# The first part of building a shortened edge list, taken from whole rows of 1661 columns to pieces of 512 columns with words in PSUM banks

**Trace summary.** One profiled execution on the slowest core, in us unless ns is written; L12 is line 12 of the kernel. 1 busy time (PEld: TensorE's weight loads), 2 busy tenths in 40 slices (PEclk: granted clock), 3 DMA queues, 4 the chain that ended last, 5 costly groups with the idle time before them and its releaser, 6 DMA issues. The chain is left out here.

```text
span 10497.1 us, 139928 instructions
## 1 busy us (share of the span) xinstructions
PE 6940.5 (66%) x27547; PEld 5115.6 (49%) x27548; DVE 5879.7 (56%) x15415; ACT 1849.5 (18%) x4288; POOL 7695.0 (73%) x8100
## 2 busy tenths in 40 slices
PE   6777777756555666666666665666666656666665
PEld 4666666644334444345555554444444434444443
DVE  6777777774565444467777776333333334444444
ACT  2333333333333333311111111000000000000000
POOL 4777777757777777777777775777777767777776
PEclk8888888865555555577777776555555555555555
DMA  6555555543333333333333332222222222222222
GB/s 199 142 142 142 143 142 142 142 121 85 107 103 95 93 92 92 87 84 92 92 92 92 92 92 70 62 63 62 63 63 63 62 58 67 65 66 65 67 65 65
DMA packets 843592, 979.82 MB, mean 93 GB/s; under 512 B 364800, under 2 KB 607155, under 8 KB 843205
## 3 DMA queue, kind: packets, MB, share of 16 engines
q0 software_dynamic: 284416, 637.53, 22.8%
q1 hardware_dynamic: 490673, 300.57, 10.5%
q10 hardware_dynamic: 68116, 38.21, 1.2%
HBM read 886.29 MB, written 63.62 MB: 90 GB/s over the span
## 5 line engine op out<-in xcount | busy, mean ns | idle before, releaser
L444 POOL DMA_INDIRECT c_rows<-rows,idx x3152 | 2977.2, 945 | 1045.3 <-issue 901.3
L1462 PE MATMUL bank<-c_onehot,c_rows 128*128 128x128 f32 x6304 | 2473.5, 497 | 1398.4 <-DMA c_rows<-rows,idx 1237.9
L1422 DVE TENSOR_TENSOR acc<-acc,bank 128x128 f32 x4816 | 1390.0, 289 | 3329.9 <-PE bank L1462 2817.6
L1462 PEld LDWEIGHTS bank<-c_onehot,c_rows 128*128 128x128 f32 x6304 | 1578.4, 312 | 2301.0 <-DMA c_rows<-rows,idx 1775.0
L444 POOL DMA_INDIRECT kv<-kv_rows,idx x1664 | 1572.7, 945 | 630.2 <-issue 494.6
L444 POOL DMA_INDIRECT w_rows<-rows,idx x1664 | 1611.0, 968 | 517.0 <-issue 505.1
L444 POOL DMA_INDIRECT m_rows<-rows,idx x1576 | 1496.8, 950 | 508.5 <-issue 467.2
L1462 PE MATMUL bank<-w_onehot,w_scaled 128*128 128x128 f32 x3328 | 1266.3, 494 | 846.5 <-ACT w_scaled L1438 782.0
L1462 PEld LDWEIGHTS bank<-w_onehot,w_scaled 128*128 128x128 f32 x3328 | 824.6, 310 | 1290.6 <-ACT w_scaled L1438 1122.7
L1438 ACT ACTIVATE w_scaled<-w_rows,w_weight 128x128 f32<-128x128 f32 x1664 | 663.0, 401 | 1420.1 <-DMA w_rows<-rows,idx 1094.6
L1563 PE MATMUL bank<-ident,m_rows 128*128 128x128 f32 x1576 | 433.0, 328 | 595.1 <-DMA m_rows<-rows,idx 587.0
(11 more groups left out here) (275 smaller groups left out, 6882.5 us busy)
## 6 DMA issues: line engine op xcount, KB each, us to landing
rel_wide<-rel_flat SPq DMA_DIRECT2D x208, 256.0 KB
w_a<-in_attr SPq DMA_DIRECT2D x208, 256.0 KB
m_resets<-short_start_pos SPq DMA_DIRECT2D x197, 256.0 KB
c_rows<-rows,idx POOLq DMA_INDIRECT x3152, 2.5
kv<-kv_rows,idx POOLq DMA_INDIRECT x1664, 2.8
w_rows<-rows,idx POOLq DMA_INDIRECT x1664, 2.5
m_rows<-rows,idx POOLq DMA_INDIRECT x1576, 2.5
q_win<-q_rows SPq DMA_DIRECT2D x208, 64.0 KB
```

Source lines behind the costliest of these rows:

```text
L444: pool.indirect_dma_start(ring[:, slot, :], None, table, bass.IndirectOffsetOnAxis(ap=mem.idx[:, slot:slot + 1], axis=0)).then_inc(gathers ...
L1422: nc.vector.tensor_tensor(window, window, mem.bank[bank][:, k % 4 * P:(k % 4 + 1) * P], ALU.add).then_inc(added, 1)
L1462: nc.tensor.matmul(mem.bank[bank][:, k % 4 * P:(k % 4 + 1) * P], source, onehot[:, m % 2, k, :], start=True, stop=True).then_inc(sums_read ...
```

**Timings so far.**

- time, median of 3 runs (lowest to highest): 10502.97 us (10502.62 to 10503.15)
- profiled execution: time, span: 10498.87 us, 10497.1 us
- busy of the span: PE, DVE, ACT, POOL: 66%, 56%, 18%, 73%
- mean granted TensorE clock: 0.626
- gathers of the w_ layer: 1664, the first at 2326.4, the last at 4443.4 us
- list operations of the first part on VectorE: 2810.3 to about 3065 us

**Task.**

```python
def _L1_gnn_ref(x, edge_filter, weight, edge_src, edge_dst):
    scale = edge_filter.sum(axis=1, keepdims=True) * weight.sum(axis=1, keepdims=True)
    msg = x[edge_src] * scale
    out = jax.ops.segment_sum(msg, edge_dst, num_segments=x.shape[0])
    return out
...
x = _layernorm(x + _L0_gnn_ref(x, src, dst, ...), axis=-1)
x = _layernorm(x + _L1_gnn_ref(x, edge_attr_8, edge_attr_64, src, dst), axis=-1)
x = _layernorm(x + _L2_gnn_ref(x, L2_gnn_W, L2_gnn_b, src, dst), axis=-1)
x = _layernorm(x + _L3_gnn_ref(x, edge_index, L3_gnn_W1, L3_gnn_b1, L3_gnn_W2, L3_gnn_b2), axis=-1)
```

**Patch.** The first part works on five pieces of at most 512 columns, which start 384 columns apart (the overlap holds the 127 columns that a kept edge may move). Each piece takes 49 operations, three to a step, each behind a wait for the one before. The targets as floats, the flags of a broken rule and the packed words lie in banks 5 and 7; the other operands are SBUF buffers, of which k, a and m are used at their first 512 columns for every piece. The list takes 136 steps for 72, so 64 more steps of the layer are unrolled, for all engines that run this pass; the second part and what follows keep their operations at later steps.

```diff
+    KEEP, OPS = 384, 21 + 4 * SHIFT_BITS
+    PIECES, STEPS = -(-ROOM // KEEP), -(-OPS // 3)
+    DONE = 1 + OPS * PIECES
-    FIRST, SECOND, MARKS = 16, 49, 55
-    steps = 72
+    FIRST, SECOND, MARKS = 16, 112, 118
+    steps = 136
...
+    def compact(self, piece, op):
+
+        dve, bank = self.nc.vector, self.mem.bank
+        start = self.KEEP * piece
+        n, out = min(512, ROW - start), min(self.KEEP, ROOM - start)
+        t, x, f = (buf[:, start:start + n] for buf in (self.t, self.x, self.f))
+        k, a, m = (buf[:, 0:n] for buf in (self.k, self.a, self.m))
+        ps_t, ps_wrong = bank[5][:, 0:n], bank[7][:, 0:n]
+        ps_word = bank[7][:, 0:512].bitcast(I32)
+        word, new = ps_word[:, 0:n], slice(start, start + out)
+        owned = self.KEEP if piece < self.PIECES - 1 else n
+        if op == 0:
+            return dve.tensor_copy(ps_t, t)
+        if op == 1:
+            return dve.tensor_tensor(k, ps_t, x, ALU.is_equal)
+        if op == 2:
+            return dve.tensor_tensor(ps_wrong, ps_t, f, ALU.not_equal)
+        if op == 3:
+            return dve.scalar_tensor_tensor(ps_wrong, k, 0.0, ps_wrong, ALU.is_equal, ALU.mult)
+        if op == 4:
+            return dve.tensor_tensor(m, x, ps_t, ALU.subtract)
+        if op == 5:
+            return dve.scalar_tensor_tensor(ps_wrong, m, 1.0, ps_wrong, ALU.is_gt, ALU.add)
+        if op == 6:
+            return dve.tensor_scalar(a, ps_t, self.first[:, 0:1], None, ALU.subtract)
+        if op == 7:
+            return dve.scalar_tensor_tensor(ps_wrong, a, float(1 << SHIFT_BITS), ps_wrong, ALU.is_ge, ALU.add)
+        if op == 8:
+            return dve.scalar_tensor_tensor(ps_wrong, t, float(N), ps_wrong, ALU.is_lt, ALU.mult)
+        if op == 9:
+            return dve.scalar_tensor_tensor(k, ps_t, float(N), k, ALU.is_lt, ALU.mult)
+        if op == 10:
+            return dve.tensor_reduce(self.wrong_of[:, piece:piece + 1], ps_wrong[:, 0:owned], AX.X, ALU.max)
+        if op == 11:
+            return dve.tensor_reduce(self.kept_of[:, piece:piece + 1], k[:, 0:owned], AX.X, ALU.add)
+        if op == 12:
+            return dve.tensor_scalar(word, f, 1.0, None, ALU.add)
+        if op == 13:
+            return dve.scalar_tensor_tensor(word, a, float(PAD), word, ALU.mult, ALU.add)
+        if op == 14:
+            return dve.tensor_tensor(word, word, k, ALU.mult)
+        if op < 15 + 4 * SHIFT_BITS:
+            bit, part = divmod(op - 15, 4)
+            shift = min(1 << bit, n)
+            if part == 0:
+                return dve.tensor_scalar(m, word, 14 + bit, 1, ALU.logical_shift_right, ALU.bitwise_and)
+            if part == 1:
+                return dve.tensor_tensor(a, word, m, ALU.mult)
+            if part == 2:
+                return dve.tensor_tensor(word, word, a, ALU.subtract)
+            return dve.tensor_tensor(ps_word[:, 0:n - shift], ps_word[:, 0:n - shift], self.a[:, shift:n], ALU.add)
+        a, m, ps_empty = self.a[:, 0:out], self.m[:, 0:out], bank[5][:, 0:out]
+        if op == self.OPS - 6:
+            return dve.tensor_scalar(a, ps_word[:, 0:out], PAD - 1, None, ALU.bitwise_and)
+        if op == self.OPS - 5:
+            return dve.tensor_scalar(m, ps_word[:, 0:out], 14, None, ALU.logical_shift_right)
+        if op == self.OPS - 4:
+            return dve.tensor_scalar(ps_empty, a, 0.0, None, ALU.is_equal)
+        if op == self.OPS - 3:
+            return dve.scalar_tensor_tensor(self.s[:, new], ps_empty, self.last_src[:, 0:1], a, ALU.mult, ALU.add)
+        if op == self.OPS - 2:
+            return dve.scalar_tensor_tensor(self.b[:, new], ps_empty, self.last_dst[:, 0:1], m, ALU.mult, ALU.add)
+        return dve.tensor_scalar(self.b[:, new], self.b[:, new], self.first[:, 0:1], None, ALU.add)
+
     def vector(self, u):
         nc, mem, dve = self.nc, self.mem, self.nc.vector
-        row, room = slice(0, ROW), slice(0, ROOM)
-        t, x, k, a, b, m, f, s, g = (buf[:, row] for buf in (self.t, self.x, self.k, self.a, self.b, self.m, self.f, self.s, self.g))
-        first_of_row = self.t[:, 0:1].to_broadcast([P, ROW])
         q = u - self.FIRST
         if u == 2:
             dve.wait_ge(self.tiles_loaded, 16)
@@ -1199,65 +1264,21 @@
         if q == 0:
             dve.wait_ge(self.rows_loaded, 32)
             dve.wait_ge(self.src_loaded, 16)
-            nc.vector.tensor_tensor(k, t, x, ALU.is_equal).then_inc(self.changed, 1)
-            nc.vector.tensor_tensor(b, f, t, ALU.not_equal).then_inc(self.changed, 1)
...
             nc.vector.tensor_copy(self.first[:, :], self.t[:, 0:1])
             nc.vector.tensor_scalar(self.last_src[:, :], self.f[:, ROW - 1:ROW], 1.0, None, ALU.add)
             nc.vector.scalar_tensor_tensor(self.last_dst[:, :], self.t[:, ROW - 1:ROW], float(PAD), self.t[:, 0:1],
                                            ALU.add, ALU.subtract).then_inc(self.changed, 1)
-            dve.wait_ge(self.changed, 13)
+        if 1 <= q < 1 + self.PIECES * self.STEPS:
+            for op in range(3 * ((q - 1) % self.STEPS), min(3 * ((q - 1) % self.STEPS) + 3, self.OPS)):
+                dve.wait_ge(self.changed, 1 + self.OPS * ((q - 1) // self.STEPS) + op)
+                self.compact((q - 1) // self.STEPS, op).then_inc(self.changed, 1)
+        if q == 1 + self.PIECES * self.STEPS:
+            dve.wait_ge(self.changed, 1 + self.OPS * self.PIECES)
+            nc.vector.tensor_reduce(self.kept[:, :], self.kept_of[:, :], AX.X, ALU.add).then_inc(self.counted, 1)
+            nc.vector.tensor_reduce(self.wrong[:, 0:1], self.wrong_of[:, :], AX.X, ALU.max)
+            dve.wait_ge(self.counted, 1)
             nc.vector.tensor_scalar(self.wrong[:, 1:2], self.kept[:, :], float(ROOM), None, ALU.is_gt)
-            nc.vector.tensor_scalar(self.wrong[0:1, 3:4], self.first[0:1, :], 0.0, None, ALU.not_equal).then_inc(self.changed, 1)
...
-            nc.vector.tensor_scalar(self.b[:, room], self.b[:, room], self.first[:, 0:1], None, ALU.add).then_inc(self.changed, 1)
+            nc.vector.tensor_scalar(self.wrong[0:1, 3:4], self.first[0:1, :], 0.0, None, ALU.not_equal).then_inc(self.counted, 1)
         k, a, m, t, s = (buf[:, :] for buf in (self.k, self.a, self.m, self.t, self.s))
```

More of the change, by code:

```diff
@@ L1118, in __init__ @@
         self.wrong, self.total = sb("wrong", [P, 4], FP), sb("total", [1, 1], FP)
+        self.wrong_of, self.kept_of, self.counted = sb("wrong_of", [P, self.PIECES], FP), sb("kept_of", [P, self.PIECES], FP), sem("counted")
         self.pair_end, self.uncovered = (sb(n, [1, SHORT_CHECKED], FP) for n in ("pair_end", "uncovered"))
@@ L1157, in sync @@
             sp.dma_start(self.f[:, 0:ROW], self.src_rows).then_inc(self.src_loaded, 16)
-        if u == 44:
-            sp.wait_ge(self.changed, 48)
+        if u == 107:
+            sp.wait_ge(self.changed, 1 + self.OPS * self.PIECES)
             sp.dma_start(self.short_src_rows, self.s[:, 0:ROOM]).then_inc(self.rows_stored, 16)
             sp.dma_start(self.short_dst_rows, self.b[:, 0:ROOM]).then_inc(self.rows_stored, 16)
-        if u == 45:
+        if u == 108:
             sp.wait_ge(self.rows_stored, 32)
@@ L1166, in sync @@
                 sp.dma_start(by_tile(out[:, :]), edges).then_inc(self.lists_loaded, 16)
-        if u == 59:
+        if u == 122:
             sp.wait_ge(self.marks_ready, 1)
@@ L1171, in sync @@
             sp.dma_start(mem.short_start_pos.rearrange("o (j p e) -> p (o j) e", p=P, e=P), by_tile(self.starts[:, :])).then_inc(self.marks_stored, 16)
-        if u == 60:
+        if u == 123:
             sp.wait_ge(self.marks_stored, 32)
             sp.dma_start(mem.short.base[:, :], mem.short_base_row).then_inc(self.base_loaded, 16)
-        if u == 71:
+        if u == 134:
             sp.wait_ge(self.flipped_read, 16)
@@ L1230, in vector @@
                                            ALU.add, ALU.subtract).then_inc(self.changed, 1)
-            dve.wait_ge(self.changed, 13)
-            nc.vector.tensor_scalar(self.wrong[:, 1:2], self.kept[:, :], float(ROOM), None, ALU.is_gt)
-            nc.vector.tensor_scalar(self.wrong[0:1, 3:4], self.first[0:1, :], 0.0, None, ALU.not_equal).then_inc(self.changed, 1)
[L1234 to L1259, removed]
-            nc.vector.tensor_scalar(self.b[:, room], self.b[:, room], self.first[:, 0:1], None, ALU.add).then_inc(self.changed, 1)
+        if 1 <= q < 1 + self.PIECES * self.STEPS:
+            for op in range(3 * ((q - 1) % self.STEPS), min(3 * ((q - 1) % self.STEPS) + 3, self.OPS)):
+                dve.wait_ge(self.changed, 1 + self.OPS * ((q - 1) // self.STEPS) + op)
+                self.compact((q - 1) // self.STEPS, op).then_inc(self.changed, 1)
@@ L1269, in vector @@
         if v == 1:
-            dve.wait_ge(self.changed, 50)
+            dve.wait_ge(self.changed, self.DONE + 2)
             nc.vector.tensor_scalar(m, self.b[:, :], PAD - 1, None, ALU.bitwise_and).then_inc(self.changed, 1)
@@ L1273, in vector @@
         if v == 2:
```

(24 more changed lines are left out.)

**Outcome.** About level: a run takes 0.33% less time than it did.

| | before | changed |
|---|---|---|
| time, median of 7 runs | 10502.97 us (10502.58 to 10503.45) | 10467.38 us (10464.07 to 10486.06) |
| ratio, 95% interval | | 0.9967 (0.9958 to 0.9977) |
| span of the profiled execution | 10497.1 us | 10484.3 us |
| gathers of the w_ layer, first to last start | 2117.0 us | 2087.6 us |

The changed kernel is 35.6 us faster.

The account below looks back on a forecast made before the run. GpSimd's gathers were taken to set the layer's pace: 32.1 us of stalls go, 1 to 2 us stay, a gain of about 30 us. Forecast 10,473 us, from 10,464 to 10,488; faster by over 0.2% had chance 0.84.

Parts of the forecast that it names:

- GpSimd's unbroken row of gathers: Edge-weighted layer: GpSimd issues 1664 gathers one behind another, 1.246 us each undisturbed; excess there lengthens the layer one for one.
- 32.1 us of stalls: First part of the list building: 187 gathers busy 208.29 us, less 0.942 us each, leaves 32.1 us excess.
- 1 to 2 us of stalls for the five adds on s_b: Last add of each piece, at most 384 columns, stays wholly in SBUF; perhaps 1 to 2 us of stalls remain.
- The stalls of the second part: Second part of the list: its checks and its stalls stay as they were.
- the whole gain to the bank operands: First part: nearly every operation gets a bank operand, so its gathers are no longer held; gain about 30 us.
- strongest way to be slower: First part: short operations hold gathers too, some 190 more stalls of 0.5 us, giving 10,600 us; slower had chance 0.05.
- the 0.8 us: Timeline before: a gather meeting a list operation with both ends in SBUF ends only 0.8 us after that operation.
- operations with both ends in SBUF: First part: list operations wholly in SBUF were said to hold the gathers that meet them, the source of the excess.
- a gather beside an add out of a bank: Timeline before: a gather beside a window add, which reads a bank, was said to keep 0.94 us.
- 2.6 us a step: VectorE, first part: three operations of 0.675 us with 0.2 us gaps, below the present 3.8 us; it stays off the path.
- The longer unrolling: The layer's 64 further unrolled steps cost GpSimd nothing, as its loop isn't touched.

**Why the prediction was right, and where a step of it was not.**

**What bounds the kernel.** The prediction took GpSimd's unbroken row of gathers for what sets the time of the edge-weighted layer, so that every stall of a gather lengthens the kernel one for one. It held. On one and the same chip, the kernel before with only its unrolling made longer took 10495.55 us, with 2117.9 us from the layer's first gather to its last; the changed kernel with one more bank operand took 10458.91 us, with 2082.5 us. The layer is 35.4 us shorter and the kernel 36.6. The profiles of the two kernels themselves, which come from different sets of runs, say the same: the layer's gathers are busy 1611.0 us before and 1576.5 us after, 34.5 us less, and its time falls from 2117.0 to 2082.5 us.

**The main cause.** In the kernel before, VectorE's 45 operations over whole rows of 1576 or 1661 columns (two reductions not counted), 34 of them 1.82 to 1.95 us long, held the gathers that started while they ran. Added up gather by gather over the 0.9435 us of an undisturbed one, the first part of the list has 34.2 us of stalls before and 0.0 us in the changed kernel. That is all but 0.3 us of what the layer's gathers lost in busy time.

**The sum was a little short.** Forecast were 30 us off the total, measured 35.6. Two terms were too small. The prediction took 32.1 us of stalls from a stretch that ends at 3065 us, while the first part's operations run on to 3075.68 us: the stretch cuts a held gather by 0.6 us and leaves out one of 2.38 us, 1.4 us over its usual length, together 2.1 us. And it left 1 to 2 us of stalls for the five adds on s_b that stay in SBUF; one gather was held by them, to 1.11 us, 0.2 us. (It called these adds the only operations wholly in SBUF. The five reductions that count the kept edges are too, but they hold no gather: the two that started inside them took 0.95 us.) The stalls of the second part were taken as unchanged, and they nearly are, 6.6 us before and 6.0 after. The 1 to 2 us that the kernel gained beyond the layer's time are not placed.

**Which half of the change brought it: the step that was wrong.** The prediction gave the whole gain to the bank operands and none to the shorter operations; its strongest way to be slower was that 190 further short operations, if they held gathers at all, would cost about 0.5 us each and bring 10,600 us. Both ends fell. With the pieces kept but all their bank tiles moved to SBUF, so that nearly every one of the 245 operations could hold a gather, the kernel was still 27.6 us faster than before (10469.69 us beside 10497.33) and its first part had 9.3 us of stalls, 0.04 us an operation. With whole rows, the old buffers and the old steps, only each operation issued as four of 416 columns, it was 23.1 us faster (10472.35 beside 10495.42), with 14.3 us of stalls. The pieces with their bank operands, the add on s_b among them, were 38.4 us faster (10458.91 beside 10497.33). So some 23 to 28 us of the gain come from short operations alone, and the bank operands bring the rest, 10.8 us beyond the same pieces in SBUF. The forecast time came out near all the same, because the bank operands do remove every stall, as it said; most of the stalls would have gone without them. What bank operands alone would bring to whole rows no run shows.

**Why short operations stall so little.** In these traces an operation with two SBUF inputs holds a gather only if it runs when the gather starts: the gather then ends 0.81 or 0.82 us after the operation, whether that is a 1.88 us row operation (2902.83 and 2903.65 us) or a 0.69 us one (2875.09 and 2875.91), and such an operation that starts later in the gather does not hold it. Nor is every start inside one a hold: with the pieces in SBUF, 19 gathers that started 0.01 to 0.09 us into an operation without a bank kept their 0.94 us. Undisturbed gathers start every 1.25 us. An operation of 1.88 us is longer than that (a gather started in each of the 34, and each held one), and where two follow one another the second catches the next gather: 2.55 and 1.62 us for 0.94 twice. A 0.69 us operation is missed by many gathers, held none by more than 0.49 us in the first part with the pieces in SBUF, and the first 0.13 us of a hold (0.94 less 0.81) were free. The prediction had read the 0.8 us off the same timeline and did not ask what it says about length.

**Which operations hold.** The prediction called them operations with both ends in SBUF. That is too wide: the reduction of the edge attributes, SBUF to SBUF, 0.67 us, leaves a gather that starts inside it at 0.95 us. What holds here has two SBUF inputs (the products and adds), or one and runs nearly twice as fast (the 1661-column shift and mask in 1.02 us where a product takes 1.89; the gather of 2889.60 us, which started inside it, took 1.78). The prediction also read off a row that a gather beside an add out of a bank keeps its 0.94 us. The reading is right, but that row can't show it: the add started 0.67 us into the gather of 2898.61 us. A better row of the same trace is the gather of 2893.61 us, which started inside a 1.22 us comparison of a bank with an SBUF tile and took 0.94 us. In the changed kernel's first part 102 gathers started inside a list operation with a bank among its operands and no other operation running, and none took over 0.96 us.

**Single-input operations at the double rate can also hold a gather later in its course.** The trace of the kernel before (VectorE, then GpSimd) has a gather that started beside no operation of the list:

```profile
3061.93 0.97 DVE L1251 TENSOR_SCALAR s_k<-s_a 128x1576 int32<-128x1576 int32 x1
...
3061.41 1.62 POOL L444 DMA_INDIRECT w_rows<-rows,idx  x1 [0.30 <-issue]
```

The comparison, one SBUF input and 1576 columns in 0.97 us where an operation of two inputs took 1.86, started 0.52 us into the gather and ended at 3062.90; the gather ended at 3063.03 us, 0.12 us behind it. In the seven profiles together 268 of the layer's gathers took over 0.97 us. Of these 240 end 0.80 to 0.83 us behind an operation that ran at their start and read no bank, and 28 end 0.12 us behind an operation of the quicker kind with one SBUF input (two of these began 0.02 and 0.03 us before their gather, the others within it); none is left over, and none of the 28 was held there by an operation with two. In the first part before, this second kind makes only 1.5 of the 34.2 us.

**VectorE stays off the path.** Forecast were 2.6 us a step for three operations below an idle time that had room for them. Measured: 0.69 us each and 0.03 us between them instead of 0.2 (the gap that the trace of the kernel before has between two window adds), 2.1 us a step. VectorE waited 232.6 us for TensorE within the first part, and GpSimd for nothing but issue (209.5 us over 687 gathers, the same 0.30 us each). The longer unrolling was forecast to cost nothing; with that alone the kernel before took 10495.55 us beside 10497.33, a ratio of 0.9999 (0.9989 to 1.0008).

**What to carry to other kernels.**

Where GpSimd's indirect DMAs set the pace, look at the longest of them and at what VectorE ran when they started; the excess over the usual length is the gain to be had. Cut VectorE's operations on two SBUF inputs, and its fast single-input ones, well below the distance between two gathers (1.25 us here) first: that alone was worth 23 us of 36 here and needs no further buffer or step. It raises VectorE's busy time (2.09 us for the 1.88 us of a row operation), so it suits a VectorE that is off the path. A bank operand removed the rest here, 10.8 us, at the price of 512-column pieces and an overlap.

**What the runs showed that was not expected.**

- A gather was held at two points: near its start, by an operation with two SBUF inputs or by one with a single SBUF input at about twice the rate (240 times in the seven profiles, to 0.80 to 0.83 us behind it), and again later, by the latter kind alone (28 times, to 0.12 us behind it). Two 0.69 us operations with two SBUF inputs, 0.04 us apart, let it through between them; two single-input ones at the higher rate, 0.99 and 1.02 us, did not, as the gather of 3175.97 us shows, which took 2.02 us.
- The operation can be the one that gets longer. In the kernel before, the mask that started 0.58 us into the gather of 2913.38 us took 1.21 us for its 1.02, and that gather kept its 0.94.
- The length of an undisturbed gather is not quite fixed between profiles of one program. In the first profile of the changed kernel (10486.06 us) every layer's gathers were longer, those before the change's place too; the busy time of attention's 1664 gathers was

```profile
L444 POOL DMA_INDIRECT kv<-kv_rows,idx x1664 | 1577.5, 948 | 631.7 <-issue 495.8
```

  and in the same kernel's later profile (10458.33 us)

```profile
L444 POOL DMA_INDIRECT kv<-kv_rows,idx x1664 | 1573.6, 946 | 627.4 <-issue 492.7
```

  Summed over the kernel's four groups of gathers (attention, w_, m_ and the two c_ passes) they are busy 3.9 + 4.9 + 5.8 + 8.6 = 23.2 us longer in the first profile, 2 to 4 ns on each of 8056, and that is most of the 27.7 us between the two spans (10484.3 and 10456.6). What sets it was not looked for.
- An integer mask over 512 columns takes 0.44 us from SBUF to SBUF and 0.69 us out of a bank, 0.25 us more; VectorE, off the path, had room for it.
